# Causal attention laid out as one static order over two images, with scores on two row halves; gated attention's split done by one copy

### What does this kernel compute?

```python
# gated attention: 128-wide q, k, v and u from one SiLU projection
qk = einsum('bns,bms->bnm', q, k) * rsqrt(128)
attn = square(relu(qk))
gated = u * einsum('bnm,bmh->bnh', attn, v)
...
# causal attention: 4 query heads on 2 key/value heads, head size 16
q = q * cos + _rotate_half(q) * sin
k = k * cos + _rotate_half(k) * sin
scores = einsum('bhtd,bhsd->bhts', q, k) / sqrt(16)
scores = where(causal, scores, -1e30)
att = softmax(scores, axis=-1)
y = einsum('bhts,bhsd->bhtd', att, v)
x = x + y @ wo.T
```

### What does the change do?

In gated attention ScalarE now squares in place, VectorE rounds the square to its high part with one copy of 128 x 1024 and subtracts once; TensorE weighs both high parts before it waits for the low ones.

Causal attention is written anew. The image loop and the preparation loop are gone: a list, made when the program is built, gives every engine the same order of units and small jobs for both images, image 0's blocks rising and image 1's falling, with raw scores about one block ahead. Each head's stack has three fp32r parts in 48 rows, and the two key/value heads lie on partitions 0 to 63 and 64 to 127 of the same tiles, with two shift rows that are turned together with the query stack. GpSimd takes the row splitting, the rotation and the stacks (before: VectorE, ScalarE and GpSimd), and its copy of the values ahead of each unit is gone. Turning jobs all use one PSUM bank, `pX`. The diff's core:

```diff
@@ -501,14 +501,15 @@
                 def weigh_values(qb, p):
                     if p == 0:
                         gated_wait(gated_made, n0 + qb + 1)
+                    gated_wait(hi_made, (n0 + qb) * PAIRS + (p + 1))
                     for j in range(2):
-                        gated_wait(lo_made, 2 * ((n0 + qb) * PAIRS) + (2 * p + j + 5))
                         hi = attn_hi[:, p % SLOTS, j * CH:(j + 1) * CH]
-                        lo = attn_lo[:, p % 2, j * CH:(j + 1) * CH]
                         pe.matmul(pO[:], Vhi[:, 2 * p + j, :], hi, start=p == 0 and j == 0, stop=False)
                         pe.matmul(pO[:], Vlo[:, 2 * p + j, :], hi, start=False, stop=False)
-                        last = pe.matmul(pO[:], Vhi[:, 2 * p + j, :], lo, start=False,
-                                         stop=p == PAIRS - 1 and j == 1)
+                    gated_wait(lo_made, (n0 + qb) * PAIRS + (p + 3))
+                    for j in range(2):
+                        last = pe.matmul(pO[:], Vhi[:, 2 * p + j, :], attn_lo[:, p % 2, j * CH:(j + 1) * CH],
+                                         start=False, stop=p == PAIRS - 1 and j == 1)
                     last.then_inc(pairs_summed, 1)
 
                 def project_out(qb):
@@ -567,12 +568,11 @@
                     for slot in range(SLOTS):
                         g = (b * (CHUNKS * PAIRS // SLOTS) + i) * SLOTS + slot
                         gated_wait(scores_ready, g + 1)
-                        gated_wait(lo_made, 2 * g + 2)
+                        gated_wait(lo_made, g + 1)
                         banks = pS[:, 2 * (slot % 2):2 * (slot % 2) + 2, :].rearrange("p j q -> p (j q)")
                         act.activation(attn[:, slot % 2, :], banks, ACT.Relu).then_inc(relu_made, 1)
                         gated_wait(relu_made, g + 3)
-                        gated_wait(pairs_summed, g + 1)
-                        act.activation(attn_hi[:, slot, :], attn[:, slot % 2, :], ACT.Square).then_inc(hi_made, 1)
+                        act.activation(attn[:, slot % 2, :], attn[:, slot % 2, :], ACT.Square).then_inc(squared, 1)
 
         @block.gpsimd
         def _(pool):
@@ -641,7 +641,7 @@
                 dve.wait_ge(sem, value)
                 dve.sem_inc(dve_gate, 1)
 
-            for credit, many in ((vb_made, 1), (q_made, 1), (vlo_made, 1), (xT_made, 1), (lo_made, 4), (gated_made, 1), (h_made, 1)):
+            for credit, many in ((vb_made, 1), (q_made, 1), (vlo_made, 1), (xT_made, 1), (lo_made, 2), (gated_made, 1), (h_made, 1)):
                 dve.sem_inc(credit, many)
             dve.sem_inc(xT_ready, 1)
             dve.sem_inc(qlo_made, 1)
@@ -713,17 +713,14 @@
                 def remainder(qb, p, between=lambda: None):
 
                     g = (n0 + qb) * PAIRS + p
-                    gated_wait(hi_made, g + 1)
-                    for j in range(2):
-                        half = attn[:, p % 2, j * CH:(j + 1) * CH]
-                        dve.tensor_tensor(half, half, half, ALU.mult).then_inc(squared, 1)
+                    gated_wait(squared, g + 1)
+                    gated_wait(pairs_summed, g + 1)
+                    dve.tensor_copy(attn_hi[:, p % SLOTS, :], attn[:, p % 2, :]).then_inc(hi_made, 1)
                     between()
                     gated_wait(pairs_summed, g + (1 + SLOTS - 2))
-                    for j in range(2):
-                        own = slice(j * CH, (j + 1) * CH)
-                        gated_wait(squared, 2 * g + (j + 1))
-                        dve.tensor_tensor(attn_lo[:, p % 2, own], attn[:, p % 2, own],
-                                          attn_hi[:, p % SLOTS, own].bitcast(F32), ALU.subtract).then_inc(lo_made, 1)
+                    gated_wait(hi_made, g + 1)
+                    dve.tensor_tensor(attn_lo[:, p % 2, :], attn[:, p % 2, :], attn_hi[:, p % SLOTS, :].bitcast(F32),
+                                      ALU.subtract).then_inc(lo_made, 1)
 
                 def gate(qb):
                     gated_wait(pairs_summed, (n0 + qb) * PAIRS + (PAIRS + SLOTS))
...
-def stack(eng, chain, chained, src, out, res, parts, signal):
...
+LEAD = 3
+BLOCKS = [(0, qb) for qb in range(CHUNKS)] + [(1, qb) for qb in reversed(range(CHUNKS))]
+PARTS = 3
+ROWS = PARTS * HD
+SHIFTS = 2
+HALF = 64
+def units_of(n):
+    return [(c, t) for c in range(BLOCKS[n][1] + 1) for t in range(CT)]
+def before_block(n):
+    return sum(CT * (qb + 1) for _, qb in BLOCKS[:n])
...
+def causal_jobs():
+    last = len(BLOCKS)
+    size = [len(units_of(n)) for n in range(last)]
+    jobs = [[[] for _ in range(size[n])] for n in range(last)]
+    chunks_in = {1: (4,), 2: (5,), 3: (6, 7), 4: (8, 9), 5: (10, 11, 12), 6: (13, 14, 15)}
+    jobs[0][0] += [("query", 2, 0), ("rows", 3)]
+    jobs[0][1] += [("query", 2, 1), ("project", 3), ("rope", 3)]
+    jobs[0][2] += [("split", 4)]
+    jobs[0][3] += [("keys", 3), ("stack", 3)]
+    for n in range(last):
+        U = size[n]
+        if n:
+            for t, kind in ((1, "out"), (2, "y"), (3, "wo"), (3, "square")):
+                jobs[n][t].append((kind, n - 1))
+            if U > 4:
+                jobs[n][6].append(("sums", n - 1))
+        for at, p in zip(((0, 4, 8), (5, 7, 12), (9, 11, 16)), chunks_in.get(n, ())):
+            rows, project, keys = at if U > 8 else (0, 4, 6)
+            if rows:
+                jobs[n][rows - 4].append(("split", p))
+            elif p > 4:
+                jobs[n - 1][size[n - 1] - 4].append(("split", p))
+            jobs[n][rows].append(("rows", p))
+            jobs[n][project] += [("project", p), ("rope", p)]
+            jobs[n][keys].append(("keys", p))
+        if n and n + 2 < last:
+            if n > 1:
+                jobs[n][max(0, U - 11)].append(("stack", n + 2))
+            jobs[n][U - 6].append(("query", n + 2, 0))
+            jobs[n][U - 5].append(("query", n + 2, 1))
+        if n + 1 < last:
+            jobs[n][U - 2].append(("shift", n + 1, 0))
+            jobs[n][U - 1].append(("shift", n + 1, 1))
+    return jobs
+def causal_plan():
+    last = len(BLOCKS)
+    raw = [(n, u) for n in range(last) for u in range(len(units_of(n)))]
+    jobs = causal_jobs()
+    ahead = before_block(1)
+    plan = [(None, [], [("split", 0), ("split", 1), ("rows", 0), ("project", 0), ("rope", 0), ("rows", 1),
+                        ("project", 1), ("stack", 0), ("keys", 0), ("query", 0, 0), ("query", 0, 1)]),
+            (None, raw[:ahead], [("rope", 1), ("split", 2), ("keys", 1), ("stack", 1), ("rows", 2),
+                                 ("query", 1, 0), ("query", 1, 1), ("project", 2)]),
+            (None, raw[ahead:ahead + 2], [("rope", 2), ("shift", 0, 0), ("shift", 0, 1), ("keys", 2), ("stack", 2),
+                                          ("split", 3)])]
+    done = ahead + 2
+    for n in range(last):
+        U, following = len(units_of(n)), len(units_of(n + 1)) if n + 1 < last else 0
+        for u in range(U):
+            target = before_block(n + 1) + (u + 1) * following // U + min(LEAD, U - 2)
+            target = max(done, min(target, len(raw)))
+            plan.append(((n, u), raw[done:target], jobs[n][u]))
+            done = target
+    plan.append((None, [], [("out", last - 1), ("sums", last - 2), ("y", last - 1), ("wo", last - 1), ("square", last - 1),
+                            ("sums", last - 1)]))
+    return plan
...
-        KT = m.sb("KT", [STACK + SHIFT, NKV, SEQ], BF16)
-        QT = m.sb("QT", [STACK + SHIFT, 3, NH, CH], BF16)
+        KT = m.sb("KT", [P, BATCH, SEQ], F32R)
+        QT = m.sb("QT", [P, 3, 2, CH], F32R)
...
+            def raw_scores(n, u, k):
+                r = before_block(n) + u
+                b, qb = BLOCKS[n]
+                c, t = units_of(n)[u]
+                diag = c == qb
+                keys = (t + 1) * P if diag else CH
+                if k == 0:
+                    wait_taken(pe, TURN["query", n, 1])
+                    wait_taken(pe, TURN["keys", chunk_order(b, c)])
+                if r:
+                    pe.wait_ge(raw_free, 2 * r + k - 1)
+                for kv in range(NKV):
+                    own = slice(kv * HALF, kv * HALF + ROWS)
+                    last = pe.matmul(pM[:, 2 * k + kv, 0:keys], QT[own, n % 3, k, t * P:(t + 1) * P],
+                                     KT[own, b, c * CH:c * CH + keys], start=True, stop=not diag)
+                if diag:
+                    for kv in range(NKV):
+                        last = pe.matmul(pM[:, 2 * k + kv, t * P:keys], identb[:], masks[:, 1, :],
+                                         start=False, stop=True)
+                last.then_inc(raw_ready, 1)
+            def scores(n, u, hh):
+                e = before_block(n) + u
+                b, qb = BLOCKS[n]
+                c, t = units_of(n)[u]
+                i, kv = divmod(hh, NKV)
+                q0 = t * P if c == qb else 0
+                own = slice(kv * HALF, kv * HALF + ROWS + SHIFTS)
```

(147 more changed lines are left out.)

740 lines of the change are left out of this document (202 added, 538 removed).

### What did one profiled run look like?

The page is one execution under the profiler, slowest core; times in us unless marked ns, Lnnn a source line. Parts: engine busy times, 40 slices in busy tenths (PEclk is TensorE's granted clock), DMA queues, the critical chain, the costliest instruction groups (busy, mean ns, idle before and its releaser), DMA issues. The chain is left out here.

```text
span 2558.8 us, 47662 instructions
## 1 busy us (share of the span) xinstructions
PE 2182.8 (85%) x11156; PEld 1260.2 (49%) x11156; DVE 1795.2 (70%) x2592; ACT 1445.1 (56%) x2213; POOL 596.3 (23%) x935
## 2 busy tenths in 40 slices
PE   5489999969999955789998996688999998649999
PEld 1468888758888844333333224333332322625554
DVE  4689999869999975677777713576777751745655
ACT  4367777647777743355655783345557577123443
POOL 3313122151132231111100010111110000236766
PEclk9589999969999985798999996598999998579999
DMA  3000000000000000000000000000000000158995
GB/s 76 0 1 0 0 0 0 1 0 0 0 0 0 0 10 0 1 1 1 1 1 1 0 1 2 1 1 1 1 1 0 1 1 0 31 118 167 166 172 116
DMA packets 41728, 56.02 MB, mean 22 GB/s; under 512 B 16768, under 2 KB 18176, under 8 KB 41600
## 3 DMA queue, kind: packets, MB, share of 16 engines
q1 hardware_dynamic: 40880, 54.35, 11.0%
q10 hardware_dynamic: 720, 0.13, 0.0%
HBM read 52.10 MB, written 2.36 MB: 21 GB/s over the span
## 5 line engine op out<-in xcount | busy, mean ns | idle before, releaser
L1415 DVE TENSOR_REDUCE ca.peaks<-ca.pM 128x1024 f32 (+4 forms) x576 | 627.6, 1133 | 219.2 <-PE ca.pM L1011 168.7
L1243 ACT ACTIVATE ca.probs<-ca.pS 128x512 f32<-128x512 f32 (+3 forms) x896 | 456.8, 555 | 229.5 <-PE ca.pS L1028 139.8
L719 DVE TENSOR_TENSOR ga.attn<-ga.attn 128x512 f32<-128x512 f32 x512 | 344.9, 714 | 53.6 <-ACT ga.attn_hi L575 51.1
L1011 PE MATMUL ca.pM<-ca.KT,ca.QT 96*128 96x512 bf16 (+4 forms) x1152 | 320.8, 386 | 38.5 <-DVE ca.peaks L1415 30.4
L572 ACT ACTIVATE ga.attn<-ga.pS 128x1024 f32<-128x1024 f32 x256 | 263.3, 1028 | 147.1 <-PE ga.pS L498 96.3
L725 DVE TENSOR_TENSOR ga.attn_lo<-ga.attn,ga.attn_hi 128x512 fp32r<-128x512 f32 x512 | 341.6, 708 | 0.0
L1028 PE MATMUL ca.pS<-ca.QT,ca.KT 99*128 99x512 bf16 (+3 forms) x896 | 285.3, 369 | 26.3 <-ACT ca.probs L1243 23.1
L575 ACT ACTIVATE ga.attn_hi<-ga.attn 128x1024 fp32r<-128x1024 f32 x256 | 272.2, 1063 | 50.8 <-PE ga.pO L510 42.1
L1039 PE MATMUL ca.pO<-ca.probs,ca.VS 128*32 128x512 f32 (+3 forms) x2304 | 295.3, 586 | 0.0
L1028 PEld LDWEIGHTS ca.pS<-ca.QT,ca.KT 99*128 99x128 bf16 (+1 forms) x896 | 77.6, 99 | 318.7 <-issue 305.9
L1314 POOL COPY ca.VS<-ca.VA 128x64 f32 x216 | 51.5, 238 | 713.6 <-PE ca.pO L1039 713.6
(11 more groups left out here) (247 smaller groups left out, 3280.4 us busy)
## 6 DMA issues: line engine op xcount, KB each, us to landing
ex.wb<-wd SPq DMA_DIRECT2D x96, 160.0 KB
ex.wb<-wd SPq DMA_DIRECT2D x48, 256.0 KB
ex.wb<-wd SPq DMA_DIRECT2D x32, 224.0 KB
ex.wb<-wd SPq DMA_DIRECT2D x80, 64.0 KB
tok.x<-x SPq DMA_DIRECT2D x16, 256.0 KB, 8.1
out<-all.H SPq DMA_DIRECT2D x16, 128.0 KB, 5.9
ro.raw<-w SPq DMA_DIRECT2D x4, 340.0 KB, 5.7
ex.wb<-wd SPq DMA_DIRECT2D x32, 28.0 KB
```

What stands on the lines that cost most here:

```text
L719: dve.tensor_tensor(half, half, half, ALU.mult).then_inc(squared, 1)
L1011: last = pe.matmul(pM[:, h, 0:keys], QT[0:STACK, qb % 3, h, t * P:(t + 1) * P], rhs, start=True, stop=not diag)
L1243: act.activation(probs[:, slot % 2, h, q0:CH], src[:, q0:CH], ACT.Exp, scale=float(HD) ** -0.5).then_inc(probs_made, 1)
L1415: dve.tensor_reduce(peaks[:, t, 2 * k:2 * k + 2, at].rearrange("p h c -> p (h c)"), pM[:, 2 * k:2 * k + 2, 0:keys], AX.X, ALU.max).then_in ...
```

### What were the times without the change?

| what | value |
|---|---|
| time, median of 3 runs (range) | 2566.21 us (2557.3 to 2573.46) |
| the profiled execution's time, and its span | 2560.65 us, 2558.8 us |
| busy in the span: PE | 2182.8 us (85%) |
| DVE | 1795.2 us (70%) |
| ACT | 1445.1 us (56%) |
| POOL | 596.3 us (23%) |
| granted TensorE clock, mean | 0.894 of full |

### What did the forecast say?

Causal attention was to be set by VectorE's reductions in the rising half and ScalarE's exponentials in the falling half: 400 + 320 = 720 us, plus 110, 65 and 25, makes 920 against 1220. Expected 2270 us, between 2190 and 2390.

### Faster or slower?

New time over old: 1.0183, so slower.

| | before | after |
|---|---|---|
| time, median (range) | 2565.94 us (2557.3 to 2573.46) | 2637.81 us (2599.16 to 2659.57) |
| ratio, 95% interval | | 1.0183, 1.0144 to 1.0222: slower, though not clearly by 2% |
| span of the profiled execution, mean clock | 2558.8 us, 0.894 | 2657.7 us, 0.818 |
| causal attention, first row split to last sums | 962 to 2172, 1210 us, clock 0.88 | 939 to 2271, 1332 us, clock 0.73 |

The times after spread by 2.3% and follow the granted clock from execution to execution (0.844 at 2599 us, 0.818 at 2660 us); the ratio, and the comparisons with the kernel after further down, go by its two fastest executions, 2611 us in the mean of 2599.16 and 2623.65, while the profiled one is its slowest. The prediction was 2270 us.

The account below looks back on a forecast made before the run.

Parts of the forecast that it names:

- off the limit: Causal attention: raw scores of two heads on two row halves at best halve that line's 320.8 us, so TensorE stops limiting.
- A unit at 2.27 us of reductions or 2.22 of exponentials: Causal attention: per unit, VectorE does two reductions of 1.133 us, ScalarE four exponentials of 0.555 us.
- 15% for semaphores and small jobs: Causal attention: an estimated 110 us on top for semaphores and each block's transposes, normalising and copies.
- 65 and 25 us: Causal stage's ends: 65 us for the first chunks at the low clock, 25 us for the tail.
- 720 + 110 = 830: Causal stage: 176 units of reductions and 144 of exponentials, 720 us, plus 110 us for semaphores and small jobs.
- One order over both images, the second preparation hidden: Causal stage: second preparation, about 115 us, goes under other work; image 1's first block is reduced during image 0's last exponentials.
- Nothing gained or lost by the change to gated attention: Gated attention: VectorE's work per pair falls, but TensorE waits only 1.4 of 192 us for it, so nothing counted.
- How it could end slower: Causal stage: TensorE, waiting on GpSimd's chains, keeps falling to half clock; stage about 1400 us, kernel about 2750; chance slower 0.05.

### Why was the prediction wrong?

The main cause: by cutting its products to 48 and 50 of the 128 rows, the change lost TensorE its clock. The granted clock over causal attention fell from 0.88 to 0.73 in the profiled executions, and the stage took 1332 us, not 1210. That it is the rows is shown both ways. With zeros added in the new kernel, and nothing else, the time fell from 2611 us (48 and 50 rows; the mean of its two best times, the median of all four being 2638) to 2546 (54 and 56) and 2519 (62 and 64), and to 2470 with all 128 rows, where the overlap of the halves is lost; the clock of the stage was 0.73, 0.81, 0.86 and 0.96. With rows cut from 96 and 99 to 66 in the kernel before, its order and instructions kept, the time rose from 2564 us to between 3010 and 3058, at a clock of 0.59 in the stage.

Point by point:

- **Scores on two row halves take TensorE "off the limit".** This is the step that failed. I halved TensorE's work on paper and left its clock at full. The halves do overlap (two raw scores in 0.63 us, one score in 0.50), but where the clock is half, a unit takes 4.60 us, not 3.09. Restoring the clock with full rows was worth 141 us of a miss of 341 (2611 - 2270), though each unit then takes 3.30 us at full clock.
- **A unit at 2.27 us of reductions or 2.22 of exponentials, about 2.6 with 15% for semaphores and small jobs.** Even at full clock and without a small job it took 3.09 us. TensorE works its products off in the order of its list, and the value products of four heads, fp32 and 1.07 us a unit, stand ahead of the score that ScalarE needs next; ScalarE waited 0.77 us for it. I had no term for them. With probabilities and values in bf16 the unit took 2.42 us at full clock with 62 and 64 rows. On full rows, where the clock held, bf16 brought the kernel to 2324 us, 146 us less than with fp32 and inside the range. Cutting the products finer does not help: by heads it cost 285 us, by queries 88 us, both on full rows.
- The two terms make 287 of the 341 us. No run changes the other 54 us, but the profile of the kernel with full rows and bf16 tells where they are not: its first exponential starts 59 us into the stage and its last one 9 us before the stage's end, where I had guessed 65 and 25 us. Between the two lie 924 us, where I had 720 + 110 = 830. So the rest is in the units and the small jobs among them; which of the two, no run shows.
- **One order over both images, the second preparation hidden.** Right: the kernel before has two windows between 1536 and 1664 us in which TensorE is busy only 38 and 40 of 64 us, and from 1088 to 2240 us no window of the kernel after falls under 55. What this alone is worth was not measured. The whole change with its clock given back by full rows took 1138 us in the stage against 1210 (I had put the old stage at 1220), and 2470 us in all, ratio 0.9633.
- **Nothing gained or lost by the change to gated attention.** Nearly right: alone it gave 11 us (2552 us, ratio 0.9957).
- **How it could end slower: TensorE, waiting for GpSimd's longer chains, keeps falling to half clock, and the stage takes about 1400 us.** The half clock came, and the stage took 1332 us, but not for that reason, and so the nearness of the number is luck. Of 1152 us (from 1088 to 2240) TensorE waited 77, for ScalarE and VectorE and never for GpSimd; in the 8 us windows between 1736 and 1784 us, at half clock, its records fill 7 to 8 us; and zero rows, with GpSimd as busy as before (131 us in the stage), brought the clock from 0.73 to 0.86.

### What carries over to other kernels?

Before packing small products into parts of the array, or cutting their rows, price them at both clocks: if TensorE is the engine that sets the pace, fewer rows can cost more in clock than the overlap saves, and zeros in the rows of its half that a product leaves empty cost nothing here (3.09 us a unit at full clock with 48 and 50 rows as with 62 and 64). Read the granted clock beside the busy share, in windows, since a TensorE that is busy all the time at half clock looks like an engine at its limit. And a TensorE that works in order must be costed by what stands ahead of the product that the next engine waits for, not by its total.

### What did the runs show of the hardware?

- Within each of the two kernels the granted clock went with the rows that products address, zero or not, and not with how much of the time TensorE was busy. In the kernel before it was half, 0.50, with 64.00 of 64 us busy at 66 rows, and 0.97 with 57.96 of 64 us at 96 and 99; in the kernel after it was 0.96 over the stage with 1038 of 1138 us busy at 128 rows, and 0.73 with 1217 of 1332 us at 48 and 50. Between the two kernels the number of rows does not compare: 66 rows had 0.59 in the old one, 62 and 64 rows 0.86 in the new one, whose products are fp32r in place of bf16 and run two at a time. Which of these differences matters was not tested.
- The kernel with 48 and 50 rows varied from 2599 to 2660 us between executions, the one with 128 rows from 2469 to 2471 us.
- Taking work from TensorE can slow a kernel: bf16 value products at 62 and 64 rows raised the time from 2519 to 2561 us, the clock of the stage falling from 0.86 to 0.61.
- fp32 products in groups of 32 columns took as long for two heads as for four (0.98 and 0.99 us to the next product).
